# Attention over head pairs: the first V steps of a pair later, the denominators turned sooner and inverted later

## The diff under test

The first step of a pair meets V five steps after its scores instead of four, the second and the third step four instead of three; the others stay at three. `gather_sums` moves from three steps behind a pair's end to two, right behind `take_av` and ahead of that step's mask. `invert` moves from four steps to five, `scale_heads` from six to seven. The spread work of the group before starts one step later, and the last two parts of the routing keep their distance to the attention by one more step.

```diff
@@ worked(n, name) and routing(n, d)
-            if g and n == step(g, 0, 0) + 7 + qq * EVERY[g] + WORK[g][name]:
+            if g and n == step(g, 0, 0) + 8 + qq * EVERY[g] + WORK[g][name]:
...
@@ TensorE
-                return [m for m in (n - 4, n - 3) if m >= 0 and (place_of(m)[2] == 0) == (m == n - 4)]
+                late = [2, 1, 1]
+                return [m for m in range(max(0, n - 6), n - 2)
+                        if m < STEPS and n == m + 3 + (late[place_of(m)[2]] if place_of(m)[2] < 3 else 0)]
...
-                            if routing(n, 5):
+                            if routing(n, 6):
                                 count(g - 1)
-            for m in range(STEPS - 3, STEPS):
-                attend(*place_of(m))
+            for n in range(STEPS, STEPS + 3):
+                for m in due(n):
+                    attend(*place_of(m))
@@ ScalarE
-                P = behind(n, 4)
+                P = behind(n, 5)
                 if P is not None and by_scalar(P):
                     invert(P)
@@ VectorE
-                if behind(n, 6) is not None:
-                    scale_heads(behind(n, 6))
+                if behind(n, 7) is not None:
+                    scale_heads(behind(n, 7))
                 if behind(n, 2) is not None:
                     take_av(behind(n, 2))
+                    gather_sums(behind(n, 2))
                 if s >= 8 * g:
                     mask(g, p, s)
-                if behind(n, 3) is not None:
-                    gather_sums(behind(n, 3))
...
-                if routing(n, 6):
+                if routing(n, 7):
                     place(g - 1)
```

More of the change, by code:

```diff
@@ L494, in routing @@
         g = place_of(n)[0]
-        return g and n == step(g, 0, 0) + 7 + 3 * EVERY[g] + WORK[g]["logits"] + d
+        return g and n == step(g, 0, 0) + 8 + 3 * EVERY[g] + WORK[g]["logits"] + d
     with nc.Block() as blk:
@@ L636, in _ @@
                         if g:
-                            o = (n - step(g, 0, 0) - 7) % EVERY[g]
-                            qq = (n - step(g, 0, 0) - 7) // EVERY[g]
+                            o = (n - step(g, 0, 0) - 8) % EVERY[g]
+                            qq = (n - step(g, 0, 0) - 8) // EVERY[g]
                             if 0 <= qq < 4 and o < 8:
```

## What the kernel has to compute

```python
L_q = exterior(q1, q2)                       # 6 numbers for each head and query
JL_k = exterior(k1, k2) @ _J6.T
attn = einsum('bqhc,bkhc->bhqk', L_q, JL_k) * 6.0 ** -0.5
attn = where(causal, attn, -inf)
attn = softmax(attn, axis=-1)
out = einsum('bhqk,bkhd->bqhd', attn, v)     # 4096 queries and keys, 64 wide
x = layernorm(x + out @ W_o + b_o)
x = layernorm(x + moe(x))                    # 8 experts, top 2
```

## The kernel as it stood

| what | number |
|---|---|
| executions, us | 1553.81, 1580.35, 1680.99 |
| profiled execution, us | 1558.14 |
| its span, slowest of 8 cores, us | 1556.5 |
| TensorE busy | 1317.4 us (85%) |
| ScalarE busy | 844.6 us (54%) |
| VectorE busy | 653.1 us (42%) |
| exp of the scores (L671) | 544 x 1045 ns, 522.1 us |
| idle before that exp | 109.2 us, of it 94.1 until scores (L549) |
| idle before the product with V (L564) | 35.5 us, of it 27.2 until the copy (L754) |

### One profiled run, no edit

The page is one execution under the profiler, slowest core; times in us unless marked ns, Lnnn a source line. Parts: engine busy times, 40 slices in busy tenths (PEclk is TensorE's granted clock), DMA queues, the critical chain, the costliest instruction groups (busy, mean ns, idle before and its releaser), DMA issues. The chain is left out here.

```text
span 1556.5 us, 26222 instructions; the slowest of 8 cores (1530.4 to 1556.5 us)
## 1 busy us (share of the span) xinstructions
PE 1317.4 (85%) x8361; PEld 656.4 (42%) x8361; DVE 653.1 (42%) x1380; ACT 844.6 (54%) x1155; POOL 252.0 (16%) x291
## 2 busy tenths in 40 slices
PE   4999657787789887899997845999899989999994
PEld 2555212222223322223232224766666565757571
DVE  4555465456446554443444361232323333232423
ACT  0222456677778787889887622223434444453512
POOL 2110010000300003000003202131414132323301
PEclk9999777899899998999998976999999999999997
DMA  8799100001100001000001196999897978879601
GB/s 128 131 199 175 52 1 1 21 21 29 67 22 21 21 21 56 21 1 21 21 21 55 26 165 165 182 192 165 163 171 138 176 148 174 172 157 156 146 24 54
DMA packets 46282, 143.23 MB, mean 92 GB/s; under 512 B 9267, under 2 KB 9811, under 8 KB 44992
## 3 DMA queue, kind: packets, MB, share of 16 engines
q0 software_dynamic: 31440, 109.88, 38.1%
q1 hardware_dynamic: 14704, 31.61, 7.7%
HBM read 193.67 MB, written 46.93 MB: 155 GB/s over the span
## 5 line engine op out<-in xcount | busy, mean ns | idle before, releaser
L671 ACT ACTIVATE PT<-pS 128x1024 bf16<-128x1024 f32 x544 | 522.1, 1045 | 109.2 <-PE pS L549 94.1
L564 PE MATMUL pAV<-PT,big 128*128 128x512 bf16 (+3 forms) x1280 | 355.1, 375 | 35.5 <-DVEq L754 27.2
L549 PE MATMUL pS<-LQZ,JLKT 64*128 64x512 bf16 (+3 forms) x1280 | 225.3, 371 | 55.0 <-ACT PT L671 45.0
L1312 PE MATMUL rpU<-xsT,big 128*128 128x288 bf16 x1408 | 205.7, 290 | 13.4 <-DVEq L1458 13.4
L1306 PE MATMUL rpG<-xsT,big 128*128 128x288 bf16 x1408 | 205.7, 290 | 9.2 <-ACTq L1375 8.1
L1457 DVE TENSOR_TENSOR rht<-rsg,rpU 128x288 bf16<-128x288 bf16 x176 | 79.9, 454 | 266.3 <-PE rpU L1312 226.1
L1374 ACT ACTIVATE rsg<-rpG 128x288 bf16<-128x288 f32 x176 | 72.4, 411 | 197.6 <-PE rpG L1306 180.0
L549 PEld LDWEIGHTS pS<-LQZ,JLKT 64*128 64x128 bf16 x1280 | 61.7, 94 | 277.7 <-issue 275.2
L564 PEld LDWEIGHTS pAV<-PT,big 128*128 128x128 bf16 x1280 | 86.0, 100 | 182.4 <-issue 176.0
L1312 PEld LDWEIGHTS rpU<-xsT,big 128*128 128x128 bf16 x1408 | 138.8, 99 | 53.5 <-issue 17.0
L1330 PE MATMUL rpD<-big,rht 128*128 128x512 bf16 x704 | 153.2, 379 | 6.8 <-ACTq L1345 5.9
(11 more groups left out here) (210 smaller groups left out, 1242.2 us busy)
## 6 DMA issues: line engine op xcount, KB each, us to landing
big<-w_gate_up POOLq DMA_DIRECT2D x88, 512.0 KB, 26.8
big<-w_down POOLq DMA_DIRECT2D x8, 2816.0 KB, 22.9
x_slots<-zrow SPq DMA_DIRECT2D x36, 258.0 KB, 17.6
xt<-x_t POOLq DMA_DIRECT2D x16, 514.0 KB, 13.8
res<-xq SPq DMA_DIRECT2D x15, 512.0 KB, 4.0
xs<-x_slots SPq DMA_DIRECT2D x7, 1032.0 KB, 18.1
x_rows<-acc SPq DMA_DIRECT2D x16, 256.0 KB, 4.3
wv<-W_v POOLq DMA_DIRECT2D x4, 512.0 KB, 14.6
```

What stands on the lines that cost most here:

```text
L549: ins = te.matmul(pS[n % 2][:, i, at:at + 512 - off], JLKT[half, kc * 128:(kc + 1) * 128], LQZ[half, p % 2, off:512], start=True, stop=Tru ...
L564: ins = te.matmul(pAV[:, i, off:512], Vb[:, kc, p, 64 * i:64 * i + 128], PT[n % RING][:, i, at:at + 512 - off], start=(kc == 0), stop=(kc ...
L671: s.activation(PT[n % RING][:], pS[n % 2][:], AF.Exp, bias=0.0, scale=SCALE).then_inc(expd, 1)
L1312: ins = te.matmul(pU[n % 2][:, 0:HALF], wgu[:, hc, 1, dc, :], xsT[e % 2][:, dc, c0:c0 + HALF], start=(dc == 0), stop=(dc == 7))
```

## A guess before measuring

TensorE and ScalarE pace the attention together, both stalled when VectorE is busy between head pairs. Gains of 11, 8 and 2 to 4 us less 6 for bunching were summed as about 14: from 1558.1 to 1544 us, range 1527 to 1564.

## On the chip

Faster: a run takes 1.2% less time than it did.

The changed kernel took 1533.85 us (median of 4 executions, 1530.21 to 1535.4), against 1567.08 us for the kernel before with one more execution beside it (1550.04 us). In some executions one die runs at a lower granted clock (0.82 to 0.88 against 0.93 in later timings of the kernel before), or a die takes longer without that; executions over 1.5% above the fastest are left out of every ratio. The ratio is 0.988, with a 95% interval of 0.9843 to 0.9917. The change is faster by about 1.2%. The profiled execution took 1535.4 us.

A forecast was written before the change was run, and what follows sets the result against it.

The forecast's parts named there:

- nine long waits: ScalarE's waits for the denominators before inverting, between head pairs: about 1.2 us back each, 11 us.
- about 8 us: TensorE's waits for the copy of the sums before V: perhaps eight long ones at about 1 us.
- 2 to 4 us more: After a 1.87 us copy stall: also 2.61 us of ScalarE idle and matmuls of 0.61 instead of 0.39.
- the two overlapping waits: 200 to 800 us: TensorE waited 26.5 us for the copy, ScalarE 29.2 for denominators; either stall soon stops the other engine.
- the bunching: Two steps without V, then two with twice the V work: 0.4 to 0.5 us more ScalarE idle in about 14 seams, 6 us.
- The way to a slower kernel: Thin steps lower TensorE's granted clock at all 31 seams, about 0.8 us each, making 1569; slower by over 2%: 0.04.
- the 14 it named: The forecast's stated sum for the whole kernel: about 14 us less than the profiled 1558.1 us.

## Review

### Why the time was right and the reasons only half

**The main cause is the part that the forecast did not price.** The change has four parts; the least visible one starts the group before's spread work (projection, layer norm, routing) one step later. Done alone on the old kernel it gave a ratio of 0.9908 (0.9869 to 0.9947) and took 13.3 us off the median core (the median of the eight cores, which scatters less than the slowest one), of the 21.3 us of the whole change. Of these 13.3 us 7.3 were found at one place in the 13-step pairs, on the two sides of one copy of the accumulator. In the old order the logits were taken there in the same step as the copy and behind its 1.50 us, and TensorE's next projection was due one step later. TensorE runs its queue in order, so the scores behind that projection waited with it: projection 1.60 us, exp 2.13 us on one core; a step later the projection waited 0.53 us. The Trainium skill's "PSUM — Partial Sum Buffer", section "Engine vs sequencer instructions", says that the queues of ScalarE and VectorE are strictly first in, first out and that matmuls keep program order; the traces agree, by these 1.60 and 2.13 us. The router's matmuls ahead of the copy waited 1.84 to 2.23 us on the eight cores, and 0.53 to 1.16 us a step later. Behind these waits TensorE's granted clock was 0.50 for 9 us on one core; with the spread work later it stayed at 1.00. About 2.5 of the 7.3 us have another source: GpSimd's addition of the residual met a mask of VectorE on all eight cores before and on three with the spread work later, and a pair whose mask is met took 19.5 to 20.1 us instead of 17.1 to 17.6. Where the other 6 us come from is not shown.

**The second cause is the turning of the denominators ahead of the masks.** Alone on the old kernel it took 4.7 us off the median core (ratio 0.9948, interval 0.9872 to 1.0023, so by itself not clear of noise in the slowest core). In the first eight pairs, which have no spread work, it is plain: copy to copy 8.35 us instead of 9.57. The 1.22 us are two masks of 0.42 us with gaps of 0.19 us that had stood between copy and turning; the loop of copy, turning, inversion, exp, mask, scaling and next copy goes through ScalarE and VectorE, and each piece in it is paid for. The forecast counted 1.2 us back for each of nine long waits, 11 us; its size per seam was right, and the stretch of the first eight pairs fell from 71.2 to 63.8 us with the turning alone, but a part of that was lost behind them. Together these two parts gave a ratio of 0.9892 (0.9866 to 0.9918), the same as the whole change's 0.988 within the intervals, and their sum on the median core, 13.3 + 4.7 = 18.0 us, is the 18.1 us that they gave together. The turning is not the only way to its share: with the spread work later, V later and the inversion later, but the denominators turned as of old, the median core gained 17.5 us.

**What failed: that later V is a gain by itself.** The forecast gave about 8 us, and 2 to 4 us more, to V met later. With V later and the spread work later, but denominators and inversion as of old, the ratio was 0.9971 (0.9941 to 1.0001), and the median core gained 5.8 us, 7.5 less than from the spread work's step alone. The copy's wait did go, from 1.68 to 0.16 us at a seam of 5-step pairs (the passage from one pair to the next), but ScalarE still stood 3.34 us at the inversion, so removing a wait inside the longer loop returned nothing: the time from copy to copy stayed at 9.57 us. And at the place in the 13-step pairs named above, later V costs: TensorE has no product with V to do ahead of the projection there. In every kernel with later V, the change included, that projection waited 2.0 to 3.3 us for the logits, and at most 0.53 us in those with the spread work later and V as of old.

The later inversion without later V was as bad: ratio 0.9999 (0.9957 to 1.0042), 12.5 us worse on the median core than the same kernel without it. With 5-step pairs the scaling then stands ahead of the next pair's copy, V waits 2.11 us and the exp 3.76 us. Later V takes that harm away: with it the same kernel's first stretch took 62.9 us instead of 72.9. Added together, on top of the other two parts, the two gave 3.2 us on the median core (21.3 against 18.1), inside the intervals. Nor did the two overlapping waits, 26.5 us for the copy and 29.2 us for the denominators, say which was worth removing; the change cut them by 15.2 and 18.4 us and the kernel gained about 1.2%, some 19 us, while the spread work's step alone gave 13.3 us on the median core.

**The price of the bunching is not settled.** Meeting V later leaves two thin steps without V and then two double ones at each seam. The forecast put them at 6 us over about 14 seams, with 1.5 us of TensorE for a double step; at a late seam one took 1.29 us. With V put back to its old steps in the last 16 pairs, these took 4.3 us less by the median of the cores, but the cores of one execution differ by 12 to 14 us there, and the median core gained 19.9 us instead of 21.3. The sign in that stretch fits; the size is open. What is shown is the place in the 13-step pairs: there a pair took 21.4 us with the change and 19.5 us with the turning and the spread work's step alone (medians over the cores).

**The way to a slower kernel came at that one place, not at every seam.** It was that thin steps lower TensorE's granted clock at each of 31 seams. At a late seam of the changed kernel the score matmuls behind the thin steps took 0.39 us, with a granted clock of 1.00, where an old stall had left 0.61 us and 0.50; the mean granted clock of the slowest core was 0.935 after and 0.928 before. But in the 13-step pairs, behind a wait of 2.54 us for the logits on one core of the changed kernel, the clock was 0.50 for 5 us.

**So the size came near with a wrong sum, and that was luck.** The forecast's terms, 11 + 8 + 2 to 4 - 6, make 15 to 17 us and not the 14 it named; a ratio of 0.988 was measured, some 19 us. A term of 13 us was missing, and two terms of some 10 us together, for later V, did not exist by themselves. What stays open is about half of the spread work's gain, 6 us, of which a part may lie in the last 16 pairs.

### What to carry to other kernels

When a schedule of steps is shifted, list for every engine what now stands ahead of what in the same step, also for the lines in the diff that look like bookkeeping: here a constant from 7 to 8 was the largest part. A wait that the profile totals is worth its time only if no longer loop runs beside it; find the loop from one repetition (copy to copy) and take pieces out of that one. Parts that each cost alone can be neutral together, so undo parts one by one and also do them one by one.

### What the hardware showed unexpectedly

While GpSimd ran its additions of the residual, some VectorE operations took several times as long. In the kernel after:

```profile
206.27 2.33 POOL L507 TENSOR_TENSOR res<-res,bob 128x1024 f32<-128x1024 f32 x1 [0.25 <-issue]
206.36 2.40 DVE L750 TENSOR_SCALAR LQZ<-LQT,signs_sb 128x512 bf16<-128x512 bf16 x1 [0.19 <-issue]
208.84 2.34 POOL L507 TENSOR_TENSOR res<-res,bob 128x1024 f32<-128x1024 f32 x1 [0.24 <-issue]
208.94 2.79 DVE L773 TENSOR_TENSOR attnT<-avs,inv 64x512 bf16<-64x512 f32 x1 [0.19 <-issue]
209.04 0.61 PE L549 MATMUL pS<-LQZ,JLKT 64*128 64x512 bf16 x2 [3.75 <-DVEq L751]
```

L773 takes 0.68 us elsewhere in this trace and L750 0.35 us, and TensorE stood 3.75 us until L750 was done. The Trainium skill's "GPSIMD Engine Reference", section "Key points", names this: the two engines share SBUF interfaces, with contention for VectorE instructions that have two SBUF inputs or run in a two-port mode; the trace agrees, by 2.79 against 0.68 us. At this pair it is the same in both kernels: the pair takes about 15 us for it instead of 8 to 10. In the 13-step pairs it is a part of the difference, since the steps decide what stands beside the addition: at one pair it met a mask on all eight cores before, and on one core after. A copy out of PSUM was not stretched by it: in the kernel with the spread work alone later, L823 took its usual 0.69 us at 295.24 us, inside an addition from 294.21 to 296.56 us.
